# Edge-maximum passes with compares in rows of 16, and the third layer's low part taken one step later

**Profile.** One profiled execution on the slowest core, in us unless ns is written; L12 is line 12 of the kernel. 1 busy time (PEld: TensorE's weight loads), 2 busy tenths in 40 slices (PEclk: granted clock), 3 DMA queues, 4 the chain that ended last, 5 costly groups with the idle time before them and its releaser, 6 DMA issues. The chain is left out here.

```text
span 2910.9 us, 69830 instructions
## 1 busy us (share of the span) xinstructions
PE 2582.2 (89%) x27756; PEld 1977.7 (68%) x27756; DVE 1881.8 (65%) x5428; ACT 1218.4 (42%) x2924; POOL 1175.8 (40%) x1385
## 2 busy tenths in 40 slices
PE   6998999996898999856999989368799999999999
PEld 3444777774565665534666656248699999999999
DVE  6997999997687787636887877251144444444444
ACT  5998888885343443423444434231121111111110
POOL 3001999993676676635777667410000000000000
PEclk8999999997999999968999999559999999999999
DMA  5002000003354555433545445519600000000000
GB/s 182 18 1 78 27 12 13 12 13 114 97 144 126 135 133 137 124 85 85 148 129 136 132 132 137 171 50 317 201 2 2 2 2 2 2 2 2 2 2 18
DMA packets 160516, 227.26 MB, mean 78 GB/s; under 512 B 59579, under 2 KB 126454, under 8 KB 159516
## 3 DMA queue, kind: packets, MB, share of 16 engines
q1 hardware_dynamic: 134184, 186.29, 20.6%
q0 software_dynamic: 22464, 35.14, 6.5%
q10 hardware_dynamic: 3540, 1.30, 0.2%
HBM read 122.95 MB, written 102.05 MB: 77 GB/s over the span
## 5 line engine op out<-in xcount | busy, mean ns | idle before, releaser
L1835 POOL DMA_INDIRECT max_row<-table,max_src_rows x640 | 723.6, 1131 | 374.7 <-issue 178.4
L2413 PE MATMUL prop<-g,adj 128*128 128x192 f16 x9216 | 770.3, 246 | 7.1 <-PEq L2084 7.1
L2413 PEld LDWEIGHTS prop<-g,adj 128*128 128x128 f16 x9216 | 759.3, 98 | 14.7 <-issue 12.4
L1717 POOL TENSOR_SCALAR e<-e 128x512 f32<-128x512 f32 (+1 forms) x625 | 365.7, 604 | 240.0 <-ACT e L1705 222.8
L1862 PE MATMUL max_far<-adj 128*96 128x512 f16 x1800 | 425.1, 382 | 4.0 <-issue 3.8
L1731 DVE TENSOR_TENSOR e<-e,a_ps 128x1024 f32<-128x1024 f32 (+1 forms) x313 | 372.1, 1194 | 33.9 <-PE a_ps L1643 13.3
L2502 ACT ACTIVATE g<-prop_state 128x96 f16<-128x96 f32 (+1 forms) x375 | 106.0, 283 | 634.7 <-DVE prop_state L2470 634.7
L1705 ACT ACTIVATE e<-s_ps 128x512 f32<-128x512 f32 (+1 forms) x625 | 335.6, 585 | 61.2 <-PE o_ps L1655 39.4
L1959 DVE TENSOR_TENSOR_SCAN max_run<-max_same,max_run,max_col 96x512 f32<-96x512 f16 x160 | 204.0, 1275 | 220.4 <-issue 198.5
L1862 PEld LDWEIGHTS max_far<-adj 128*96 128x96 f16 x1800 | 223.7, 125 | 165.8 <-issue 13.4
L2468 DVE SCALAR_TENSOR_TENSOR part<-prop,coef,prop_base 128x96 f32<-128x96 f32 x384 | 120.4, 314 | 312.7 <-PE prop L2413 226.2
(11 more groups left out here) (273 smaller groups left out, 3448.1 us busy)
## 6 DMA issues: line engine op xcount, KB each, us to landing
weights<-max_rows_w SPq DMA_DIRECT2D x52, 400.0 KB
rows_dram<-max_out SPq DMA_DIRECT2D x100, 192.0 KB
weights<-adj SPq DMA_DIRECT2D x48, 400.0 KB
ws_w<-weights SPq DMA_DIRECT2D x50, 384.0 KB
max_same<-same_dram SPq DMA_DIRECT2D x196, 96.0 KB
rows_dram<-adj SPq DMA_DIRECT2D x96, 192.0 KB
ws_w<-weights SPq DMA_DIRECT2D x50, 288.0 KB
max_row<-table,max_src_rows POOLq DMA_INDIRECT x640
```

The costliest lines, as they stand in the source:

```text
L1717: nc.gpsimd.tensor_scalar(e_tile(u), e_tile(u), math.exp(10.0), math.exp(-10.0), ALU.min, ALU.max).then_inc(clipped, 1)
L1835: nc.gpsimd.indirect_dma_start(row[i % RING][:, j, :], None, table_dram, bass.IndirectOffsetOnAxis(ap=src_rows[:, 4 * n + j:4 * n + j + 1] ...
L2413: return nc.tensor.matmul(sums(step, t), adj[:, k, t * P:(t + 1) * P], states[:, k, :], start=start and t % 2 == 0, stop=k == END - 1 and ...
```

**Timings so far.**

- median of 3 runs: 2908.07 us
- profiled execution, its own time: 2912.67 us
- its span: 2910.9 us
- TensorE matmul busy: 2582.2 us (89%)
- VectorE busy: 1881.8 us (65%)
- ScalarE busy: 1218.4 us (42%)
- GpSimd busy: 1175.8 us (40%)
- 600 key compares on VectorE (L1937): 164.5 us, mean 326 ns
- 640 gathers on GpSimd (L1835): 723.6 us, mean 1131 ns

**Computes.**

```python
def _sage_pool_layer(x, src, dst, Wp, bp, Ws, Wn, b, n_nodes):
    m = jax.nn.relu(x @ Wp + bp)
    agg = jax.ops.segment_max(m[src], dst, num_segments=n_nodes)
    agg = jnp.where(jnp.isfinite(agg), agg, 0.0)
    return x @ Ws + agg @ Wn + b
...
h = jnp.maximum(_layernorm(x), 0.0)
x = x + attention_over_edges(h, qW, kW, vW, src, dst)
h = jnp.maximum(_layernorm(x), 0.0)
y = l2norm(relu(sage(h, ..., Wp1, bp1, Ws1, Wn1, b1)))
x = x + l2norm(sage(y, ..., Wp2, bp2, Ws2, Wn2, b2))
h = jnp.maximum(_layernorm(x), 0.0)
x = x + segment_sum((h @ weight_G)[src] * edge_weight, dst) + bias_G
h = jnp.maximum(_layernorm(x), 0.0)
x = x + sixteen_steps_of_propagation(h, src, dst)
```

**Modification.** The buffer `key_hot` keeps its size and changes its order: before, each of three sets had its 400 columns in a row; after, the 16 columns of one source tile of all three sets lie together (25 tiles x 3 sets x 16). Each compare writes 25 rows of 16 elements, 96 bytes apart, with its input seen as 25 rows of 16, and each of the six matmuls reads them so. In the third layer `keep_low(t)` goes from step t + 6 to step t + 7 on VectorE.

```diff
             nc.vector.memset(eps[:, :], 1e-5).then_inc(eps_made, 1)
             for s in range(LAST_STEP + 1):
-                if 0 <= s - MULTIPLY < T:
-                    keep_low(s - MULTIPLY)
+
+                if 0 <= s - 1 - MULTIPLY < T:
+                    keep_low(s - 1 - MULTIPLY)
                 if 0 <= s - 1 < T:
                     add(s - 1)
...
-        key_hot = [sb(f"key_hot{i}", [P, WIN, KEYS], F16) for i in range(2)]
+        key_hot = [sb(f"key_hot{i}", [P, T, WIN, GROUP], F16) for i in range(2)]
...
-                        mm = nc.tensor.matmul(strip_ps[n % 2][:, 0:KEYS], lane_w[n % 2][:, h, w, :], key_hot[n % 2][:, w, :],
+                        mm = nc.tensor.matmul(strip_ps[n % 2][:, 0:KEYS], lane_w[n % 2][:, h, w, :], key_hot[n % 2][:, :, w, :],
                                               start=w == 0 and h == 0, stop=w == WIN - 1 and h == 1)
...
-                    nc.vector.tensor_scalar(key_hot[n % 2][:, w, :], columns, keys[:, WIN * n + w:WIN * n + w + 1], None, ALU.is_equal).then_inc(hots_ready, 1)
+                    nc.vector.tensor_scalar(key_hot[n % 2][:, :, w, :], columns.rearrange("p (k d) -> p k d", d=GROUP), keys[:, WIN * n + w:WIN * n + w + 1], None, ALU.is_equal).then_inc(hots_ready, 1)
```

**Predicted.** The prediction saw no single limit in the edge-maximum passes (VectorE, TensorE and GpSimd in steps of 4.3 to 4.7 us) and no gain there; the third layer's 7 us gave 2908 - 7 = 2901 us, range 2892 to 2922.

**After the run.** New time over old: 1.0053, so slower.

With the change the kernel takes 2927.07 us (median of 14 runs, 2912.42 to 2939.11), the kernel before 2911.47 us beside it (14 runs, 2906.08 to 2916.08). The ratio is 1.0053, with a 95% interval of 1.0034 to 1.0072: some 16 us slower. The times also spread over 27 us instead of 10.

What follows compares the result with a forecast made beforehand.

Steps and rivals of the forecast that it cites:

- a key compare would keep its 0.26 us on VectorE: Edge-maximum passes: each compare, unchanged in count and size, still takes 0.26 us writing 25 rows of 16; passes bring nothing.
- the rows would be free on TensorE: Edge-maximum passes: six matmuls over whole rows take 1.18 us; one more matmul reading rows of 16 costs 0.17 us.
- VectorE's idle time ahead of the scans: Edge-maximum passes: 0.3 to 0.6 us of idle time; where it doesn't hold slower compares, up to 0.15 us per step passes.
- the third layer's later low part: Third layer: VectorE's add starts at 1909.79 instead of 1910.58; gives back 0.6 us per pair, 7 us over 12 pairs.
- the way to the other side: Passes: odd 25 rows halve VectorE's compare rate, 0.1 us more each, up to 30 us in all; chance of slower 0.25.
- two prices, 2916 and 2931 us: Whole kernel with half-rate compares: 2908 - 7 + 30 = 2931 us if 30 us goes through, 2916 us with half.

**Why the prediction was wrong.**

It forecast 2901 us (2892 to 2922) and faster; the kernel takes 2927.07 us, 0.53% slower than before.

1. That a key compare would keep its 0.26 us on VectorE with the output in rows: this step failed, and it is the main cause. With the output in 25 rows of 16 a compare takes 408 ns in the mean instead of 326, three take 1.07 us instead of 0.78 to 0.82, and all 600 take 213.4 us of VectorE instead of 164.5. The rows alone, without the third layer's part, make the kernel 0.73% slower (2931.27 against 2915.74 us). Neither gaps nor short rows as such do it: with 50 rows of 8 a compare takes 328 ns and the kernel 2912.14 us. What is left is the odd count; the distance from row to row, 96 bytes against 48, wasn't varied alone. In the compiled program the compare's input is one run of 400, since its 25 pieces touch, and its output 25 rows. The Trainium skill, on the page VectorE: DVE Perf Modes, section Mode 2×_2P, says that an instruction with one tensor input uses both read ports only if the outermost dimension is even, or odd and equal for input and output. The same page of the Trainium skill gives four elements per cycle in section Mode 4×_2P, for both ports with two packed 16-bit elements each. By the two together the compare falls from four elements per cycle to two. The traces agree in direction, with 408 ns for 25 rows and 328 ns for 50, though a compare does not take twice the time. GpSimd shows a difference too: its gathers that start during a key compare last 1.42 us in the mean before and 1.31 us with 50 rows, but 1.00 us with the 25 rows alone. The other way out of the rule, an input that is itself cut in 25 rows with gaps, wasn't tried.

2. That the rows would be free on TensorE: right. Six matmuls over them take 1.18 us, as before.

3. That VectorE's idle time ahead of the scans, 0.3 to 0.6 us, would hold part of a slower compare: right in kind. With the 25 rows alone the compares take 49 us more, other VectorE work gets 13 us shorter, and the two passes last 15.9 us longer (1144.5 against 1128.6 us). How much comes through depends on the gathers being there. With the gathers left out but for four blocks per pass, the same slower compares cost 3 us (2783.95 against 2781.0 us), and the scans wait 57.1 us less for 56.2 us more of compares. With the gathers, one more scan of 0.35 us per step on VectorE cost 54 us. And with the slower compares but the compare of the lanes taken away (0.25 us per step), the kernel is level with before again (ratio 1.0006), on a chip on which the slower compares were not run alone. What about the gathers makes VectorE's time count is not shown. One idea is that after a late gather VectorE works back to back until it has caught up, and that each 0.3 us taken from its room makes that longer; but gathers held up by memsets on GpSimd cost next to nothing (4.).

4. GpSimd's gathers had no term in the forecast. The slower compares went with longer gathers, 1193 ns instead of 1131, 39.7 us in all. But the same kind of load put on GpSimd alone, memsets of 37.0 us and gathers 26.8 us longer, cost 1.6 us by the medians (interval of the ratio 0.9989 to 1.0045). So it is at most a part of the loss; what share of it goes this way stays open.

5. That the third layer's later low part would give back 0.6 us per pair over 12 pairs, 7 us: the mechanism was right, the term too large. The layer went from 92.8 to 89.8 us, 3 us; the later low part alone measured a ratio of 0.998, not apart from 1. Both factors were mis-sized. A pair went from 4.58 to 4.14 us, 0.44 us less: VectorE's add was taken to start when TensorE's sum is ready, at the time of before, but TensorE now waits 0.80 us for the low part itself, since that read frees one of its two output buffers, and the sum comes later. And only nine steps from pair to pair run at this pace, 41.4 us before and 37.4 after, 4.0 us; 5 of the 14 waits that were counted lie behind the last pair.

6. The prediction named the way to the other side: an odd 25 rows, 0.1 us more per compare, of which up to 0.15 us per step goes through. That is what happened, with 0.08 us per compare, but only 0.25 was given to slower. Its two prices, 2916 and 2931 us, lie on both sides of the 2927. That they fit so well is in part luck: both counted a gain of 7 us in the third layer that was 3.

**What to carry to other kernels.**

When an output of a 16-bit one-input VectorE instruction is cut into rows, make the number of rows even (here 50 rows of 8 instead of 25 of 16), and look at how the input is described too, as pieces that touch become one run. In a step that TensorE fills to 90% and VectorE to 80%, VectorE's idle time isn't spare as such: some 0.3 us per step of it was worth 2 to 3 us per kernel without the gathers, and 15 to 54 us with them. A buffer that is emptied a step later frees the reader but makes the writer wait, so price both before counting the whole wait as gain.

**What the runs showed of the hardware that was not expected.**

- How long a gather on GpSimd takes depends on where it starts against VectorE's work. By the timelines, sorted by what VectorE does when the gather starts: those that start in a key compare last 1.42 us in the mean before the change (129 of them) and 1.02 us after it (148); those that start in the lane weights' multiply behind it last 1.46 and 1.74 us; those that start in a scan 0.98 and 0.97 us, close to the 0.94 us of the shortest. Two gathers of the run with the rows alone, one that starts early in the compares and one ahead of the five far one-hots:

```profile
905.15 1.07 DVE L1937 TENSOR_SCALAR max_key_hot<-adj,max_tables 128x400 f16<-128x400 f16 x3
905.22 0.94 POOL L1835 DMA_INDIRECT max_row<-table,max_src_rows  x1 [0.31 <-issue]
906.14 0.54 DVE L1939 TENSOR_TENSOR max_lane_w<-adj,max_tables 128x768 f16<-128x768 f16 x1
906.47 2.35 POOL L1835 DMA_INDIRECT max_row<-table,max_src_rows  x1 [0.30 <-issue]
906.61 1.39 DVE L1969 TENSOR_SCALAR adj<-adj,node_numbers 128x512 f16<-128x512 f16 x5
```

- Leaving out all but 32 of 640 gathers took 132 us off a kernel whose TensorE is busy over 90% from 800 to 1100 us, and 170 us on the slower chip, where it also had the extra scan. Two chips that differ by 40 us for the kernel before came to 2781.0 and 2783.12 us without the gathers, the second with the extra scan: the difference between the chips went away with them.
- Two additions of 0.25 and 0.35 us per step on VectorE cost 15.5 and 54 us by the medians. Part of the gap is in what VectorE has to do: with the slower compares it is busy 35.8 us more in the passes, as the far one-hots get shorter, with the scan 59.6 us. But of the first 15.9 us come through and of the second all, 60.1 us. Why wasn't settled.
